# A selective-scan kernel: softplus by a sigmoid form, and a second state whose input product moves from VectorE to GpSimd

### What does this kernel compute?

```python
dt = softplus(dt_r @ dt_w + dt_b)            # max(x, 0) + log(1 + exp(-|x|))
h  = exp(dt_t[..., None] * A) * h + (dt_t * u_t)[..., None] * B_t[:, None, :]
y_t = einsum('bds,bs->bd', h, C_t)           # summed over the 16 states
y  = (ys + u * D) * silu(z)
```

### Which lines change?

The softplus: before, log(1 + e) with e = exp(-|x|) was the smaller of a logarithm and a polynomial of e, made by ScalarE (Square) and two VectorE steps for each half of 512 tokens. After, it is the larger of 2*sigmoid(-|x| - ln 2) and the logarithm, with one VectorE step over all 1024 tokens; |x|, relu, the sigmoid, exp and ln are each one 128x1024 ScalarE instruction over both PSUM banks. ScalarE loads the sigmoid's table and then the table of exp and ln again, once in each item. GpSimd's dt and dt*u are whole instead of halves. The states: 8 and 12 instead of 8 alone have their row of B spread by a DMA, their input product made by GpSimd and their decay written to PSUM by ScalarE. The projections of the next item, their evictions, the SiLUs and the input scale stand one slot earlier; the residual of m1 stands at slot 15 instead of 13. The order of the decays on ScalarE is changed to match.

```diff
+OWNS = (8, 12)
+PLAIN = NS - len(OWNS)
+
+
+def plain_upto(s):
+
+    return s + 1 - sum(o <= s for o in OWNS)
...
-HALF_B = -0.75
-REST = 3.0 - HALF_B ** 2
-ABOVE_ONE = 1.0 + 2.0 ** -23
+    return PLAIN * q.n + plain_upto(s)
+
+
+
+BELOW_ONE = 1.0 - 2.0 ** -23
+LN_2 = math.log(2.0)
...
+        OWN_LOADS, OWN_INPUTS = ((2, 8), (4, 8))
...
-            def load_own(q):
-
+            def load_own(q, i):
+
+                s = OWNS[i]
                 sp.wait_ge(ph.bc_rows, 16 * (q.n + 1))
                 carry_wait(sp, passed)
-                wait(sp, ph.own_b, q.n)
-                sp.dma_start(b_row[:], bc_dram[q.par][OWN:OWN + 1, :].broadcast_to([P, L])).then_inc(ph.b_row, 16)
...
-                def step(m, h):
-
-                    cols = slice(h * HL, (h + 1) * HL)
-                    pool.wait_ge(ph.poly, 4 * m.n + 2 * h + 2)
-                    if h == 0:
-                        wait(pool, ph.da, decays(m + -1))
-                        wait(pool, ph.own_a, m.n - 1)
-                        wait(pool, ph.dtu, 2 * (m.n - 1))
-                    nc.gpsimd.tensor_tensor(dt[m.par][:, cols], relu[:, cols], logs[:, cols], ALU.add).then_inc(ph.dt, 1)
-
-                def scaled_step(m, h):
-
-                    cols = slice(h * HL, (h + 1) * HL)
-                    pool.wait_ge(ph.dt, 2 * m.n + h + 1)
-                    if h == 0:
-                        pool.wait_ge(ph.us, 2 * m.n + 1)
-                        wait(pool, ph.dbu, (NS - 1) * (m.n - 1))
-                    nc.gpsimd.tensor_tensor(dtu[m.par][:, cols], dt[m.par][:, cols], us[m.par][:, 0, cols], ALU.mult).then_inc(ph.dtu, 1)
+                def step(m):
+
+                    pool.wait_ge(ph.log, m.n + 1)
+                    wait(pool, ph.da, decays(m + -1))
+                    wait(pool, ph.own_a, len(OWNS) * (m.n - 1))
+                    nc.gpsimd.tensor_tensor(dt[m.par][:], relu, logs[:], ALU.add).then_inc(ph.dt, 1)
+
+                def scaled_step(m):
+
+                    pool.wait_ge(ph.dt, m.n + 1)
+                    pool.wait_ge(ph.us, 2 * m.n + 1)
+                    wait(pool, ph.dbu, PLAIN * (m.n - 1))
+                    nc.gpsimd.tensor_tensor(dtu[m.par][:], dt[m.par][:], us[m.par][:, 0, :], ALU.mult).then_inc(ph.dtu, 1)
...
-                in_slot = 7
+                in_slot = 6
                 split_slot = 9
-                dt_slots = (10, 11)
-                step_slots = (11, 12)
+                dt_slot, step_slot = 11, 12
...
-                            own_input(q)
+                        if s in OWN_INPUTS:
+                            own_input(q, OWN_INPUTS.index(s))
...
-                        if left > 0 and s in dt_slots:
-                            step(q + 1, dt_slots.index(s))
-                        if left > 0 and s in step_slots:
-                            scaled_step(q + 1, step_slots.index(s))
+                        if left > 0 and s == dt_slot:
+                            step(q + 1)
+                        if left > 0 and s == step_slot:
+                            scaled_step(q + 1)
...
-                        if not first and s == (13 if (q + -1).m1 else 15):
+                        if not first and s == 15:
...
-                def own_decay(q):
-
-                    o = V_A + (OWN if q.m1 else 0)
+                def own_decay(q, s):
+
+                    o = V_A + (s if q.m1 else 0)
                     a = wpost[q.par][:, o:o + 1]
-                    act.wait_ge(ph.scan, NS * q.n + OWN - 1)
-                    nc.scalar.activation(bbc_flat[g_par(OWN)], dt[q.par][:], ACT.Exp, scale=a).then_inc(ph.own_a, 1)
+                    act.wait_ge(ph.scan, NS * q.n + s - 1)
+                    nc.scalar.activation(bbc_flat[g_par(s)], dt[q.par][:], ACT.Exp, scale=a).then_inc(ph.own_a, 1)
...
-                ahead = {0: (1, 2), 1: (3,), 2: (4, 5), 3: (6,)}
-                ahead.update({s: (s + 2,) for s in range(5, NS - 2)})
+                ahead = {0: (1, 2), 1: (3, 4), 2: (5,)}
+                ahead.update({s: (s + 2,) for s in range(4, NS - 2)})
...
-                    if s in (1, 2, 3, 4):
-                        h, z = (s - 1) % 2, s < 3
-                        act.wait_ge(ph.pre_mm, U * m.n + s)
-                        if s == 1:
-                            wait(act, ph.dt, 2 * m.n)
+                    for u in {1: (1, 2), 2: (3,), 3: (4,)}.get(s, ()):
+                        h, z = (u - 1) % 2, u < 3
+                        act.wait_ge(ph.pre_mm, U_MM * m.n + u)
+                        if u == 1:
+                            wait(act, ph.dt, m.n)
                         bias = 0.0 if z else w[:, col["conv_b"]:col["conv_b"] + 1]
                         nc.scalar.activation(raw[:, int(z), h * HL:(h + 1) * HL], banks[h], ACT.Identity, bias=bias).then_inc(ph.pre_ev, 1)
-                    if s in (6, 7):
-                        h = s - 6
-                        act.wait_ge(ph.pre_mm, U * m.n + 5 + h)
+                    if s in (5, 6):
+                        h = s - 5
+                        act.wait_ge(ph.pre_mm, U_MM * m.n + 5 + h)
...
-                    if s in (8, 9):
-                        h = s - 8
+                    if s == 7:
                         bias = w[:, col["dt_b"]:col["dt_b"] + 1]
-                        act.wait_ge(ph.pre_mm, U * m.n + 7 + h)
-                        bank = banks[1 - h]
-                        if s == 8:
-                            act.wait_ge(ph.us, 2 * m.n + 2)
-                            if not m.m1:
-                                act.wait_ge(ph.bcx, m.n + 1)
-                        nc.scalar.activation(absx[:, h * HL:(h + 1) * HL], bank, ACT.Abs, bias=bias)
-                        nc.scalar.activation(relu[:, h * HL:(h + 1) * HL], bank, ACT.Relu, bias=bias).then_inc(ph.pre_ev, 1)
+                        act.wait_ge(ph.pre_mm, U_MM * (m.n + 1))
+                        act.wait_ge(ph.us, 2 * m.n + 2)
+                        nc.scalar.activation(absx, both_banks, ACT.Abs, bias=bias)
+                        nc.scalar.activation(relu, both_banks, ACT.Relu, bias=bias).then_inc(ph.pre_ev, 1)
...
-                    if s == 3:
+                    if s == 2:
                         act.preload_act_table_set(SILU)
-                    if s == (5 if m.m1 else 8):
+                    if s == (4 if m.m1 else 6):
                         act.preload_act_table_set(LN_EXP)
...
                 def log_parts(m, s):
 
-                    if s in (8, 9):
-                        cols = slice((s - 8) * HL, (s - 7) * HL)
-                        act.wait_ge(ph.pre_ev, U * m.n + s - 1)
-                        nc.scalar.activation(expx[:, cols], absx[:, cols], ACT.Exp, scale=-1.0).then_inc(ph.ex, 1)
-                        if s == 8:
-                            wait(act, ph.poly, 4 * (m.n - 1) + 4)
-                            act.wait_ge(ph.ex, 2 * m.n + 1)
-                            nc.scalar.activation(qbank, expx[:, cols], ACT.Square, bias=half_b).then_inc(ph.poly_in, 1)
-                    if s in (10, 11):
-                        h = s - 10
-                        cols = slice(h * HL, (h + 1) * HL)
-                        act.wait_ge(ph.ex, 2 * m.n + h + 1)
-                        wait(act, ph.dt, 2 * m.n)
-                        nc.scalar.activation(logs[:, cols], expx[:, cols], ACT.Ln, bias=one_c).then_inc(ph.ln, 1)
-                        if s == 11:
-                            act.wait_ge(ph.poly, 4 * m.n + 2)
-                            nc.scalar.activation(qbank, expx[:, cols], ACT.Square, bias=half_b).then_inc(ph.poly_in, 1)
+                    if s == 8:
+                        act.preload_act_table_set(SIGMOID)
+                        act.wait_ge(ph.pre_ev, U_EV * (m.n + 1))
+                        if not m.m1:
+                            act.wait_ge(ph.bcx, m.n + 1)
+                        nc.scalar.activation(sig, absx, ACT.Sigmoid, bias=minus_ln2, scale=-1.0).then_inc(ph.sig, 1)
+                        act.preload_act_table_set(LN_EXP)
+                        wait(act, ph.dt, m.n)
+                        nc.scalar.activation(logs[:], absx, ACT.Exp, scale=-1.0).then_inc(ph.ex, 1)
+                        act.wait_ge(ph.ex, m.n + 1)
+                        nc.scalar.activation(logs[:], logs[:], ACT.Ln, bias=one_c).then_inc(ph.ln, 1)
 
...
-                        if not q.m1 and s == OWN - 2:
-                            own_decay(q)
-                        if left > 0 and s == 3:
+                        if not q.m1 and s + 2 in OWNS:
+                            own_decay(q, s + 2)
...
-                    if s in (2, 3):
-                        h = s - 2
-                        pe.wait_ge(ph.pre_ev, U * m.n + 1 + h)
+                    if s in (1, 2):
+                        h = s - 1
+                        pe.wait_ge(ph.pre_ev, U_EV * m.n + 1 + h)
                         proj(2 + h, banks[h], [w[:, W_CONV + k * DI:W_CONV + (k + 1) * DI] for k in range(PAIRS)], taps(h))
```

(129 more changed lines are left out.)

43 lines of the change are left out of this document (21 added, 22 removed).

### What did one profiled run look like?

The page is one execution under the profiler, slowest core; times in us unless marked ns, Lnnn a source line. Parts: engine busy times, 40 slices in busy tenths (PEclk is TensorE's granted clock), DMA queues, the critical chain, the costliest instruction groups (busy, mean ns, idle before and its releaser), DMA issues.

```text
span 4053.8 us, 39869 instructions
## 1 busy us (share of the span) xinstructions
PE 3457.0 (85%) x9296; PEld 1346.8 (33%) x9296; DVE 3789.8 (93%) x2774; ACT 2304.9 (57%) x2738; POOL 3278.0 (81%) x1850
## 2 busy tenths in 40 slices
PE   3889888899888888889888888888888888877888
PEld 1333333333333333333333333333333333332222
DVE  3999999999999999999999999999999999995556
ACT  2444344454666656666566666666666666644665
POOL 3888888999999998998899989999899899982000
PEclk8999999999999999999999999999999999998999
DMA  5555555655655555555555555555555555552322
GB/s 158 179 190 181 184 188 186 196 184 189 200 178 190 179 183 188 182 183 184 180 187 184 182 186 180 185 185 181 186 180 185 187 178 188 179 170 88 135 100 92
DMA packets 259275, 711.52 MB, mean 176 GB/s; under 512 B 56865, under 2 KB 75041, under 8 KB 259073
## 3 DMA queue, kind: packets, MB, share of 16 engines
q1 hardware_dynamic: 259200, 710.66, 53.0%
HBM read 654.24 MB, written 22.74 MB: 167 GB/s over the span
## 4 chain that ended last, share of the span: by engine, by line
issue 32%; DVE 26%; POOL 16%; PE 13%; ACT 9%; DMA 1%; DVEq 1%; SPq 1%; POOLq 0%; ACTq 0%
POOL prod L621 14%; DVE psum L1377 13%; DVE hst L1389 9%; PE psum L1091 4%; PE psum L1288 2%; DVE psum L1400 2%; ACT raw L849 2%; PE psum L1111 2%; ACT raw L850 2%; PE psum L1277 2%; ACT raw L879 2%; DVE hid L1501 1%; ACT logs L889 1%; PE psum L1244 1%; PE psum L1079 1%
## 5 line engine op out<-in xcount | busy, mean ns | idle before, releaser
L621 POOL TENSOR_TENSOR prod<-hst,c_sb 128x1024 f32<-128x1024 f32 x1024 | 2408.9, 2358 | 333.9 <-DVE hst L1389 304.4
L1389 DVE TENSOR_TENSOR_SCAN hst<-dA,psum 128x1024 f32<-128x1024 f32 x960 | 2194.2, 2286 | 28.9
L1091 PE MATMUL psum<-prod,ident 128*128 128x512 f32 x4096 | 1998.3, 611 | 41.4 <-POOL prod L621 40.8
L1377 DVE TENSOR_TENSOR psum<-dtu,psum 128x1024 f32<-128x1024 f32 x960 | 1160.5, 1209 | 3.1 <-POOL dtu L663 3.0
L781 ACT ACTIVATE dA<-dt,wpost 128x1024 f32<-128x1024 f32 x720 | 817.8, 1144 | 401.0 <-DVE hst L1389 376.3
L1091 PEld LDWEIGHTS psum<-prod,ident 128*128 128x128 f32 x4096 | 791.7, 195 | 751.2 <-issue 520.2
L1079 PE MATMUL psum<-bcp,select 128*128 128x512 bf16 x1920 | 588.7, 389 | 422.7 <-DVE hst L1389 406.8
L1079 PEld LDWEIGHTS psum<-bcp,select 128*128 128x128 bf16 x1920 | 139.7, 98 | 1142.5 <-DVE hst L1389 950.4
L1111 PE MATMUL psum<-xin,wpre 128*128 128x512 f32 (+1 forms) x960 | 395.1, 615 | 25.4 <-DMA xin<-R 23.2
L825 ACT ACTIVATE raw<-psum 128x512 f32<-128x512 f32 x128 | 75.9, 595 | 453.1 <-PE psum L1111 453.1
L1501 DVE TENSOR_TENSOR hid<-hid,gbc 128x1024 f32<-128x1024 f32 x128 | 152.7, 1222 | 116.8 <-ACT hid L1030 116.6
(11 more groups left out here) (159 smaller groups left out, 2463.7 us busy)
## 6 DMA issues: line engine op xcount, KB each, us to landing
c_sb<-bc_rows SPq DMA_DIRECT2D x1024, 512.0 KB, 3.8
b_row<-bc_rows SPq DMA_DIRECT2D x64, 512.0 KB, 4.8
gbc<-gate_rows SPq DMA_DIRECT2D x64, 512.0 KB, 7.1
xin<-stage SPq DMA_DIRECT2D x192, 128.0 KB, 3.7
wpre<-wall_dram_m SPq DMA_DIRECT2D x48, 322.0 KB, 4.1
xin<-R SPq DMA_DIRECT2D x64, 128.0 KB, 3.6
bc_rows<-rows SPq DMA_DIRECT2D x64, 128.0 KB, 4.3
wpre<-wall_dram_m SPq DMA_DIRECT2D x16, 386.0 KB, 4.3
```

The lines of the kernel that those rows point to most:

```text
L621: nc.gpsimd.tensor_tensor(prod[g_par(s)][:], hst[s % 4][:], c_sb[s % 4][:], ALU.mult).then_inc(ph.prod, 1)
L1091: i = nc.tensor.matmul(ypsum[:, h, :], ident[:], prod[g_par(s)][:, h * HL:(h + 1) * HL], start=(s == 0), stop=(s == NS - 1))
L1377: nc.vector.tensor_tensor(bbc_flat[g_par(s)], dtu[q.par][:], bbc_flat[g_par(s)], ALU.mult).then_inc(ph.dbu, 1)
L1389: nc.vector.tensor_tensor_scan(hst[s % 4][:], dA[s % 4 if q.m1 else q.par][:], bbc_flat[g_par(s)], 0.0, ALU.mult, ALU.add).then_inc(ph.sca ...
```

### What were the times without the change?

| | before |
|---|---|
| median of 3 runs | 4058.25 us (4055.66 to 4058.26) |
| profiled execution | 4055.74 us, its span 4053.8 us |
| VectorE (DVE) busy | 3789.8 us, 93% |
| TensorE (PE) busy | 3457.0 us, 85% |
| GpSimd (POOL) busy | 3278.0 us, 81% |
| ScalarE (ACT) busy | 2304.9 us, 57% |
| DMA queue, share of 16 engines | 53.0% |
| mean granted TensorE clock | 0.971 |
| GpSimd, state by C row, 128x1024 | x1024, 2408.9 us, mean 2358 ns |
| VectorE scan, 128x1024 | x960, 2194.2 us, mean 2286 ns |
| VectorE input product, 128x1024 | x960, 1160.5 us, mean 1209 ns |
| ScalarE decay of one state, 128x1024 | x720, 817.8 us, mean 1144 ns |

### Faster or slower?

Slower: a run takes 1.9% more time than it did.

The kernel after takes 4134.98 us (median of 4, 4134.3 to 4135.69) against 4056.95 us before: ratio 1.0191, 95% interval 1.0179 to 1.0203. It is 78 us slower; the prediction had it 57 us faster. The profiled execution of after has a span of 4133.7 us.

What follows compares the result with a forecast made beforehand. VectorE was taken to set the pace in 64 items; gains of 48 x 0.45 + 16 x 2.3 = 58 us, less some 5 for the middle norm, gave about 4004, a little lower with shorter waits: 4000 us, range 3935 to 4045.

Steps and rivals of the forecast that it cites:

- VectorE sets the pace, and loses one product per item: In the 64 scan items, VectorE is busy 2579 of 2600 us; one 128x1024 input product of 1.2 us leaves it per item.
- four softplus steps of 0.6 us become one of 1.2 us: On VectorE, four 128x512 softplus steps become one 128x1024 step of about 1.2 us, saving 1.1 us per item.
- decays 9 and 11 come late on ScalarE: In 48 second-kind items, decay 9 ends 0.8 us late behind evictions, decay 11 another 1.0 behind the softplus: about 1.8 us.
- the sum for an m1 item: In each of 48 second-kind items, late decays cost about 1.8 of the 2.3 us saved, leaving 0.4 to 0.5 us.
- the other side: ScalarE's chain or a GpSimd backlog holds VectorE over 3 us per second-kind item: about 4070 us; chance of slower 0.06.
- GpSimd just fits at 53.2 us against VectorE's 53.8: Per item GpSimd gains a 2.36 us product and loses about 0.3 us, from 51.1 us; it fits except in middle-norm items.
- the items of the first kind gain 2.3 us: The 16 items of the first kind keep the full 2.3 us that VectorE saves per item.
- the middle norm: In the few items with it GpSimd does not fit; they give back perhaps 5 to 10 us, some 5 in the sum.

### Why was the prediction wrong?

**Main cause.** The change is slower because ScalarE's new softplus block stands in its queue ahead of decays that VectorE needs in the same item. With nothing changed but ScalarE's order (decays 9 and 10, those of states 9 and 10, before the evictions of |x| and relu, decay 11 before the sigmoid's table load) the kernel took 4027.9 us instead of 4135.0. That is 107 us, more than the 78 us lost, and turns the change from 1.9% slower to 0.7% faster. The second cause is VectorE's new softplus step, which reads two SBUF tensors and so waits for the GpSimd instruction under way: with one of the inputs in PSUM, and the order of ScalarE left as in the change, the kernel took 4094.0 us, 41 us less. Both mended, it took 3976.7 us. (The form with an input in PSUM gives the second half of the tokens the first half's sigmoid: it shows the time of the work, and is no kernel to use.)

**What failed in the prediction.** It found the main cause and priced it too low: the late decays at 1.8 us per m1 item, where VectorE waited 3.13 us, and the new softplus step at 1.2 us, where it took 2.2. It had an m1 item gain 0.45 us, and the item lost 1.96. It also held that GpSimd could take the second state for nothing, and it could not.

**Step: VectorE sets the pace, and loses one product per item.** Right for the kernel before: VectorE was busy 2579 of the 2600 us from 900 to 3500 us, and its products fell by 77 us over the kernel.

**Step: four softplus steps of 0.6 us become one of 1.2 us.** This term was mis-sized: 1.2 us, where the step took 2.03 us on average and 2.22 in the m1 items, so that a saving of 1.1 us became 0.2 (2.36 us from start to start for the four, 2.15 for the one). The figure came from steps that had one input in PSUM; the new one has both in SBUF. In the trace of after the step ended 1.07 to 1.14 us after the GpSimd instruction that was under way at its start, in all 63 items with such an instruction; the one without took 1.22 us. In most items of the first kind only a short GpSimd instruction was under way, and the step took about 1.25 us, as forecast. With one input in PSUM each half took 0.68 us, beside a busy GpSimd too. The section "Who interferes with whom" of the Trainium skill's page "SBUF — State Buffer" states the rule: a VectorE instruction with two SBUF inputs contends with a GpSimd one that reads SBUF, and the second to start blocks until the first has finished. The traces agree, and both ways round: with the decays put ahead, a GpSimd instruction of 0.43 us took 1.20 us on average where VectorE's step had started ahead of it.

**Step: decays 9 and 11 come late on ScalarE.** The mechanism was right, down to the two decays (the one behind the evictions of |x| and relu, the other behind the whole softplus block); the size was not. The forecast had 0.8 and 1.0 us, 1.8 in all; VectorE waited 2.04 and 1.09 us, 3.13 in all. It let the eviction start where it did before, together with the scan of state 8. The eviction started 0.94 us after that scan, because it waits for a projection on TensorE, and that stands behind the sum of state 5, which waits for GpSimd's product:
```profile
1993.17 1.98 PE L1084 MATMUL psum<-prod,ident 128*128 128x512 f32 x4 [0.42 <-POOL prod L632]
1994.99 1.02 PE L1104 MATMUL psum<-us,wpre 128*128 128x512 f32 x2
```
It is the second state that makes GpSimd late there: with state 8 alone on GpSimd, and all else as after, the eviction started with the scan of state 8 again (0.02 us before it) and the two waits were 1.08 and 1.09 us, together 2.17, not far from the forecast. The forecast took the second state as free on GpSimd and so missed what GpSimd's lateness does to ScalarE by way of TensorE.

Single pieces of this don't add up. Moving decay 9 alone ahead took its wait of 2.04 us away and gave 7 us in all (4128.3 us). VectorE came to its next waits a microsecond earlier and stood there longer: 2.19 instead of 1.09 us for decay 11, which came no earlier, and 3.23 instead of 2.21 us in the softplus step, until the same GpSimd product had ended.

**Step: the sum for an m1 item.** The bookkeeping nearly closes: 55.98 us before, less 1.24 for the product, less 0.2 for the steps, plus 3.13 of waits is 57.7; measured 57.94. With the two right sizes the forecast would have been a slower kernel. The outcome that the forecast named as the other side (over 3 us of waiting per m1 item, 4070 us) is what happened in its wait; the longer softplus step, which it did not hold, is most of the rest.

**Step: GpSimd just fits at 53.2 us against VectorE's 53.8.** Its busy time did fit, at 52.6 us in an m1 item of after, but the conclusion that the second state costs nothing was wrong. With the second state moved and the softplus left as before the kernel took 4053.2 us, ratio 0.9991 (0.9982 to 1.0001), though VectorE had 1.24 us less to do in each item: an m1 item took 55.87 us. GpSimd was left waiting for VectorE only 0.4 us per item, and for TensorE 2.4 us, which had been 0.1 us before; VectorE waited for TensorE 0.7 us, which it had not done before. The forecast compared busy times and left out such waits. Which piece of TensorE's queue makes them was not tried.

**Step: the items of the first kind gain 2.3 us.** They gained 1.4 us each (655.7 for 672.6 us in 12 intervals). With one input of the softplus step in PSUM they took 646.6 us, a gain of 2.2 each. So the two SBUF inputs account for most of the rest here as well, though VectorE's step took only 1.25 us: in one of these items of after a GpSimd instruction of 0.43 us took 1.41 beside it. The 7 intervals with the middle norm lost 1.2 us each.

**What is left open.** The two parts don't add. The softplus part by itself cost 100 us (4156.0 us) and the second state by itself brought nothing, yet the second on top of the first brought 21 us. These came in the items of the first kind (680.2 to 655.7 us in 12 intervals); an m1 item took 57.83 us without the second state and 57.94 with it. How much a slower TensorE clock bears was not separated either. The mean granted clock was 0.971 before, 0.957 after, 0.978 with the decays ahead and 0.985 with both mended, so part of the 107 us can be TensorE at its higher clock again, as a consequence of the order.

### What carries over to other kernels?

Work moved or lengthened on an engine that is 57% busy is priced by what stands behind it in that engine's queue, not by its busy share: list what the limiting engine needs from it next, and issue that first. When a VectorE instruction is rewritten, look at where its inputs lie: two in SBUF beside a busy GpSimd cost a wait for the instruction in flight, one in PSUM does not. Before relieving the limiting engine, take the next engine's busy time together with the waits that it will have, and see whether that sum already reaches the goal; and ask what it holds up when it runs late.

### What did the runs show of the hardware?

- A VectorE step with two SBUF inputs (128x1024, float32) takes 1.22 us with GpSimd idle, and in the kernel after otherwise ends 1.08 us after the GpSimd instruction under way, from 1.2 to 3.3 us in all. With the decays ahead it ended 1.31 us after it in most items, since a short cast on GpSimd (0.29 us) still ran in between. A GpSimd instruction that comes second waits in its turn (1.29 for 0.43 us). VectorE's scan and input product, each with one input in PSUM, kept 2.29 and 1.21 us beside the same GpSimd.
- In the kernel after, a gap on TensorE goes with a lower granted clock behind it. In one m1 item TensorE is idle for 5.24 us and the four matmuls that sum a state then take 3.56 us, against 1.88 us a little later. The same gap stands in all 38 items between 1300 and 3500 us, with a clock of 0.50 to 0.57 in the 1.2 us behind each. It is not the only thing that goes with a lower clock: in the kernel before no gap of TensorE in that stretch is longer than 2.2 us, and the mean clock there is 0.97, not 1. Columns: stretch, length, busy time of TensorE, its weight loads, VectorE, ScalarE and GpSimd, granted clock, DMA share, GB/s:
```profile
2002.00:2007.90 5.90, 4.26 (x11) 1.55 (x10) 4.77 (x4) 5.84 (x6) 5.74 (x7) 1.00 0.72 236
...
2013.20:2014.40 1.20, 1.20 (x3) 0.78 (x4) 1.20 (x1) 1.11 (x1) 1.19 (x1) 0.50 0.02 5
...
2018.00:2026.00 8.00, 7.43 (x20) 2.90 (x19) 7.93 (x6) 3.33 (x3) 8.00 (x4) 1.00 0.29 90
```
```profile
2013.18 1.03 PE L1072 MATMUL psum<-bcp,select 128*128 128x512 bf16 x2 [5.24 <-DVE hst L1382]
2014.01 3.56 PE L1084 MATMUL psum<-prod,ident 128*128 128x512 f32 x4
...
2017.84 1.88 PE L1084 MATMUL psum<-prod,ident 128*128 128x512 f32 x4
```
The clock is at 0.50, its lower level of 1.2 GHz, in the stretch behind the gap, and at 1.00, 2.4 GHz, in the stretches ahead of the gap and from 2018 us on. GpSimd worked without a gap behind these matmuls up to 2035.3 us, so no time is put down to the clock here.
